# Blocked triangular solve of a gated delta rule: products in wide operations, solved rows kept in PSUM, routing projected alone

**Profile.** One profiled execution on the slowest core, in us unless ns is written; L12 is line 12 of the kernel. 1 busy time (PEld: TensorE's weight loads), 2 busy tenths in 40 slices (PEclk: granted clock), 3 DMA queues, 4 the chain that ended last, 5 costly groups with the idle time before them and its releaser, 6 DMA issues. The chain is left out here.

```text
span 603.2 us, 14797 instructions
## 1 busy us (share of the span) xinstructions
PE 414.5 (69%) x5688; PEld 298.8 (50%) x5688; DVE 496.5 (82%) x1853; ACT 283.9 (47%) x511; POOL 379.5 (63%) x712
## 2 busy tenths in 40 slices
PE   4897395598939889415068998644489625398657
PEld 3775274475716666113026974532466323375527
DVE  4987749437589999979999969899997799999153
ACT  5234533587566656505145648351725442315170
POOL 1663003310469888889898989889898989881000
PEclk9999567598769878857568999677879766889588
DMA  8500000000002481152001000720000000000003
GB/s 194 150 1 1 2 0 1 0 1 3 3 0 73 112 171 39 35 96 47 1 2 37 36 2 2 165 50 1 2 1 1 2 2 2 1 1 1 4 0 136
DMA packets 35414, 20.72 MB, mean 34 GB/s; under 512 B 25616, under 2 KB 31120, under 8 KB 35216
## 3 DMA queue, kind: packets, MB, share of 16 engines
q1 hardware_dynamic: 35344, 19.78, 13.6%
HBM read 11.45 MB, written 8.32 MB: 33 GB/s over the span
## 5 line engine op out<-in xcount | busy, mean ns | idle before, releaser
L1472 DVE TENSOR_TENSOR psum<-psum,arena 128x192 f32<-128x192 f32 (+2 forms) x192 | 81.2, 469 | 0.0
L523 PE MATMUL psum<-hnT,keep 128*128 128x512 f32 x128 | 68.4, 684 | 18.3 <-ACT kqs L755 15.9
L1476 DVE TENSOR_TENSOR arena<-arena,psum 128x192 f32<-128x192 f32 (+2 forms) x192 | 79.5, 454 | 0.0
L1023 POOL TENSOR_TENSOR arena<-arena 128x360 f32<-128x360 f32 (+14 forms) x120 | 70.8, 590 | 9.4
L1022 POOL TENSOR_TENSOR arena<-arena 128x360 f32<-128x360 f32 (+14 forms) x120 | 69.8, 582 | 9.4
L1020 POOL TENSOR_TENSOR arena<-arena 128x360 f32<-128x360 f32 (+14 forms) x120 | 66.7, 556 | 9.4
L620 PEld LDWEIGHTS psum<-keep,gbuf 128*128 128x128 f32 x248 | 58.4, 310 | 16.5 <-issue 7.8
L582 PE MATMUL psum<-sq,keep 128*128 128x512 f32 x48 | 34.5, 885 | 42.4 <-DVE gbuf L1498 42.4
L1436 DVE SCALAR_TENSOR_TENSOR psum<-arena,psum 128x8 f32<-128x8 f32 (+6 forms) x336 | 60.5, 246 | 0.0
L620 PE MATMUL psum<-keep,gbuf 128*128 128x128 f32 x248 | 56.2, 379 | 5.1 <-DVE gbuf L1527 5.1
L523 PEld LDWEIGHTS psum<-hnT,keep 128*128 128x128 f32 x128 | 26.6, 217 | 53.4 <-ACT kqs L755 24.7
(11 more groups left out here) (230 smaller groups left out, 1047.1 us busy)
## 6 DMA issues: line engine op xcount, KB each, us to landing
scratch<-s SPq DMA_DIRECT2D x24, 256.0 KB, 2.8
arena<-scratch SPq DMA_DIRECT2D x24, 256.0 KB, 5.3
arena<-in_xT_dram SPq DMA_DIRECT2D x3, 672.0 KB
out_dram<-h SPq DMA_DIRECT2D x7, 256.0 KB, 2.0
keep<-in_late_dram SPq DMA_DIRECT2D x1, 1453.5 KB, 6.8
arena<-in_early_dram SPq DMA_DIRECT2D x1, 896.0 KB, 4.9
arena<-in_xT_dram SPq DMA_DIRECT2D x1, 588.0 KB
out_dram<-h SPq DMA_DIRECT2D x1, 192.0 KB, 1.9
```

The costliest lines, as they stand in the source:

```text
L523: mm(psum[:, o, :], wproj[1 - w][:, c * 128:(c + 1) * 128], hnT[:, b:b + 4].rearrange("p b j t -> p (b j t)"), start=True, stop=True).then ...
L1023: link(tt(below, below, ar(D30[c % 2] + 2 * LATE * r, (0, r), (1, 2 * LATE)), ALU.mult))
L1472: done(hh, tt(ps(S * hh, (w, a), (1, w)), ps(2 * S + 192 * hh + k * w, (0, a), (1, w)), key(hh, a + k, (1, a), (0, w)), ALU.mult))
L1476: done(hh, tt(col(hh, 0, a), col(hh, 0, a), ps(S * hh, (w, a), (1, w)), ALU.add))
```

**Starting point.**

| | kernel before |
|---|---|
| time, median of 3 runs | 606.87 us (605.43 to 607.81) |
| time of the profiled execution | 604.7 us |
| its span | 603.2 us |
| DVE busy | 496.5 us (82%), 1853 instructions |
| PE busy | 414.5 us (69%) |
| POOL busy | 379.5 us (63%), 712 instructions |
| ACT busy | 283.9 us (47%), 511 instructions |
| mean granted TensorE clock | 0.803 |

**Reference program.**

```python
scores = softmax(h @ Wgate); rw, sel = top_k(scores, 2); rw = rw / rw.sum(-1)
q = l2norm(silu(h @ Wq)); k = l2norm(silu(h @ Wk)); v = silu(h @ Wv)      # 8 heads x 64
beta = sigmoid(h @ Wb); g = -exp(A_log) * softplus(h @ Wa + dt_bias)
def step(S, x):                       # one state per expert, only at tokens that chose it
    S = S * exp(g_t)
    delta = (v_t - k_t @ S) * beta_t
    S = S + outer(k_t, delta)
    return S, (q_t * scale) @ S
core = sum_e w_full[e] * o[e]         # 31 steps
core = rmsnorm(core) * o_norm_weight * silu(h @ Wg)
h = h + core @ Wo
```

**Modification.** In the blocks of DVE's solve, the six products of one row with the rows above it in its block per pair of heads and step become one wide product and one wide sum per head (the product plain, with a broadcast key, instead of a multiply and add with one scalar per partition). The row's scaling by beta and the key's norm leaves the row step: it moves into the keys, and into one multiplication per block at the end. Solved rows stay in PSUM and are not written back; the three of a block that need a decay to its end are multiplied with it from PSUM, and the fourth is used as it is. Both heads share one instruction for the weights, the sums and the decay of the lower rows.

On POOL the four dependent operations of a step stay four, but the decay follows the row's mask without a wait between, the logarithms are made once in one table for both uses, and two helper tables are no longer made; the late rows get one more multiplication per pair. The first pair's keys are made on DVE.

The routing columns are projected alone (32 matmuls of 20 columns after the first four projections of the scores), DVE copies them out of PSUM, and the first pair's values come behind the scores of the third pair. In the tail, the second half of the last output and its norm are ordered differently on PE and ACT. The core of the diff, with "..." where lines are left out:

```diff
-            def first_values():
-                for a, z in FIRST:
-                    o = bank()
...
+            def routes():
+
+                for k in range(2):
+                    for b in range(16 * k, 16 * k + 16):
+                        last = mm(psum[:, PB[k], 20 * (b - 16 * k):20 * (b - 16 * k) + 20], hnT[:, b].rearrange("p j t -> p (j t)"), late_("wr"),
                                   start=True, stop=True, skip_group_check=True)
-                    last.then_inc(bank_filled, 1)
+                    last.then_inc(routes_done, 1)
...
+                if c == 0:
+                    routes()
...
+                part(0, 0, 16).then_inc(core_done, 1)
+                part(1, 0, 8)
+                squares(0, 4)
+                part(1, 8, 16).then_inc(core_done, 1)
+                squares(4, 8)
...
-            first_values()
             scores(0)
             scores(1)
             scores(2, 0)
             scores(2, 1)
+            values(0)
             gates(0)
...
-            first_values()
+            for n in range(2):
+                act.wait_ge(hnT_taken[n], NG // 2)
             scores(0)
             log_and_exp()
             act.wait_ge(routed, 1)
             f(fade[:], gg[:], ACT.Exp).then_inc(fade_made, 1)
+            norm(0, 0)
+            decays(0, 1)
             decays3(0)
-            norms(0)
-            decays(0, 1)
             scored(0, 1)
+            norm(0, 1)
             scored(0, 0)
             scores(1)
...
-            last_inverse(0)
-            last_inverse(1)
+            for i in range(4):
+                last_inverse(i)
             last_squares(1)
-            for i in range(2, 8):
+            for i in range(4, 8):
                 last_inverse(i)
...
+                for b, a, n, w in mine:
+                    m = n if a else n - 1
+                    last = tt(row(b, 0, m), ar(M0 + MASK_AT[b] + (n - 1) * w, (0, 2), (-w, m), (1, w)),
+                              grid(gg, H * TP, 2 * c * TP + a + n - 1, (TP, 2), (-1, m), (0, w)), ALU.mult)
...
+                    for b, a, n, w in mine:
+                        if a:
+                            last = tt(row(b, n - 1 + k), row(b, n - 2 + k), row(b, n - 1 - k), ALU.add)
...
                        grid(minus, 2 * T, r, (T, 2), (1, n), (0, m)), ALU.mult).then_inc(kk_made, 1)
-                pool.wait_ge(kk_made, 3 * c + 2)
-                pool.wait_ge(fade_made, 1)
-                for r, n, d in ((1, 3, 3), (4, 25, 4)):
-                    last = tt(ar(KI0[c % 2] + 4 * r, (4 * T, 2), (4, n), (1, d)), ar(KK0[c % 2] + 33 * r - 1, (992, 2), (33, n), (-1, d)),
-                              grid(fade, H * TP, 2 * c * TP + r, (TP, 2), (1, n), (0, d)), ALU.mult)
...
-                pool.wait_ge(coef_done, 3 * c + 2)
-                link(tt(ar(W30, (2 * LATE, T), (LATE, 2), (1, LATE)), ar(M30, (LATE, T), (0, 2), (1, LATE)),
-                        grid(bk, 4 * T, 2 * T * (c % 2), (1, T), (T, 2), (0, LATE)), ALU.mult))
...
-                    v = ar(G30 + 2 * LATE * r, (1, 2 * LATE))
-                    link(tt(v, v, ar(W30 + 2 * LATE * r, (1, 2 * LATE)), ALU.mult))
+                    v = ar(G30 + 2 * LATE * r, (LATE, 2), (1, LATE))
+                    valued = done(tt(v, v, ar(M30 + LATE * r, (0, 2), (1, LATE)), ALU.mult))
                     if r == 0:
+                        pool.wait_ge(pool_step, valued)
                         break
                     below = ar(G30, (2 * LATE, r), (1, 2 * LATE))
+                    done(tt(below, below, ar(D30[c % 2] + 2 * LATE * r, (0, r), (1, 2 * LATE)), ALU.mult))
+                    pool.wait_ge(pool_step, valued)
                     link(tt(ar(P30, (2 * LATE, r), (LATE, 2), (1, LATE)), ar(G30 + 2 * LATE * r, (0, r), (LATE, 2), (1, LATE)),
                             ar(KK0[c % 2] + 32 * r, (1, r), (992, 2), (0, LATE)), ALU.mult))
                     link(tt(below, below, ar(P30, (2 * LATE, r), (1, 2 * LATE)), ALU.add))
-                    link(tt(below, below, ar(D30[c % 2] + 2 * LATE * r, (0, r), (1, 2 * LATE)), ALU.mult))
...
+                x = xx(ROWS, (1024, 2), (32, T), (1, T - ROWS))
+                link(tt(x, ar(P30, (LATE, 2), (2 * LATE, T), (2, T - ROWS)), ar(P30 + 1, (LATE, 2), (2 * LATE, T), (2, T - ROWS)), ALU.add))
+                tt(x, x, grid(bk, 4 * T, 2 * T * (c % 2), (T, 2), (1, T), (0, T - ROWS)), ALU.mult).then_inc(x3_done, 1)
...
-            dve.wait_ge(bank_free, ends["values", 0])
+            for k in range(2):
+                dve.wait_ge(routes_done, k + 1)
+                last = nc.vector.tensor_copy(rts[:, :, 16 * k:16 * k + 16].rearrange("p c b -> p b c"),
+                                             psum[:, PB[k], 0:320].rearrange("p (b c) -> p b c", c=20))
+            link(last)
...
-                tt(bk[:, c % 2], beta[:, 2 * c:2 * c + 2, 0:T], inv[:, 0], ALU.mult).then_inc(coef_done, 1)
+                    dve.wait_ge(kk_made, 2 * c)
+                tt(minus[:], fade[:, two, 0:T], inv[:, 0], ALU.mult).then_inc(minus_half, 1)
...
                 tt(weigh[:, c % 2].rearrange("p h (t i) -> p h t i", i=2), grid(share, 2 * TP, 0, (0, 2), (2, T), (1, 2)),
...
+                dve.wait_ge(kqs_zero, 1)
+                turn_scores(0, 0)
+                turn_scores(0, 1)
+                dve.wait_ge(turned, 2)
+                norm(0, 0)
+                turn_scores(1, 0)
+                dve.wait_ge(fade_made, 1)
+                dve.wait_ge(beta_done, 1)
+                tt(fade[:], fade[:], beta[:], ALU.mult).then_inc(fade_beta, 1)
+                dve.wait_ge(fade_beta, 1)
+                key_scales(0)
+                dve.wait_ge(coef_done, 2)
+                for r, m in ((1, 15), (16, 30)):
+                    tt(ar(KK0[0] + 32 * r, (992, 2), (32, 15), (1, m)), ar(KQS0 + 64 * r + 1, (2048, 2), (64, 15), (1, m)),
+                       grid(minus, 2 * T, r, (T, 2), (1, 15), (0, m)), ALU.mult).then_inc(kk_made, 1)
+                turn_scores(1, 1)
+                dve.wait_ge(turned, 4)
+                norm(0, 1)
...
+                    return done(nc.vector.tensor_reduce(ps(2 * S + 288, (w // 2, 2 * n), (1, w // 2)),
+                                                        ar(TT0, (w, 2 * n), (2, w // 2), (1, 2)), AX.X, ALU.add))
+
...
+                    return done(tt(xx(33 * a, (1024, 2), (32, n), (1, w // 2)), ps(2 * S + 288, (n * w // 2, 2), (w // 2, n), (1, w // 2)),
+                                   grid(bk, 4 * T, 2 * T * (c % 2) + a, (T, 2), (1, n), (0, w // 2)), ALU.mult))
...
-                link(nc.vector.tensor_copy(ps(2 * S + 384, (1, 4 * T)), weigh[:, c % 2].rearrange("p h x -> p (h x)")))
...
+
+                    def now(hh, r, *dims):
...
+                    def faded(hh, k, *dims):
+                        return ar(FA0 + FADE_AT[-1] * hh + FADE_AT[b] + k * w, *dims, (1, w))
...
                     def value(hh, r):
-                        done(hh, stt(col(hh, r), now(hh, r), bk[:, c % 2, hh, r:r + 1], ar(M0 + MASK_AT[b] + (r - a) * w, (1, w)),
...
-                        x = now(hh, a, r - a)
-                        done(hh, tt(x, x, ar(ST0 + STEP_AT[-1] * hh + STEP_AT[b] + (r - a - 1) * w, (0, r - a), (1, w)), ALU.mult))
-
-                    entered = list(steps_of)
+                        x = now(hh, a, (w, r - a))
...
+                        after(ended[hh] if a else max(ended))
+                        loaded[hh] = done(nc.vector.tensor_copy(now(hh, a, (w, n)), col(hh, a, n)))
+                    if a:
+                        after(max(ended))
+                        whole = done(nc.vector.tensor_copy(ps(3 * S + 384, (48, 2), (1, w)),
+                                                           ar(FA0 + FADE_AT[b] + (2 * n - 2) * w, (FADE_AT[-1], 2), (1, w))))
...
-                        for s in range(r - 1, a - 1, -1):
+                        m = r - a
+                        for hh in range(2):
+                            after(valued[hh])
+                            made[hh] = done(tt(ar(PB0 + 168 * hh, (w, m), (1, w)), now(hh, r, (0, m)), key(hh, r, a, m), ALU.mult))
+                        for hh in range(2):
+                            after(made[hh])
+                            x = now(hh, a, (w, m))
+                            added[hh] = done(tt(x, x, ar(PB0 + 168 * hh, (w, m), (1, w)), ALU.add))
+                        if b and r == top:
+                            after(summed_of)
+                            total = sums(b - 1)
+                        if b and r == top - 1:
+                            after(total)
+                            scales(b - 1)
+                        if a and r == a + 1:
...
-                                if s == r - 1:
-                                    dve.wait_ge(head_step[hh], ready[hh])
-                                k0 = KI0[c % 2] + 4 * T * hh + 4 * r + r - 1 - s
-                                done(hh, stt(now(hh, s), col(hh, r), arena[:, k0:k0 + 1], now(hh, s), ALU.mult, ALU.add))
...
```

(150 more changed lines are left out.)

146 lines of the change are left out of this document (43 added, 103 removed).

**Predicted.** DVE's row steps were taken to set the time, with POOL level beside them. From 606.9 us, 28 for the solves, 6 for the start and 2 for the tail leave about 571; predicted 572 us, 560 to 589.

**Effect.** Change in run time: -4.2%.

The changed kernel takes 580.26 us (median of 4 runs, 577.82 to 585.25), the kernel before 606.15 us in the same comparison. The ratio is 0.9582 with a 95% interval of 0.9511 to 0.9652, so about 26 us are gone. The prediction was 572 us with a range of 560 to 589.

A forecast was written before the change was run, and what follows sets the result against it.

The forecast's parts named there:

- DVE's terms: DVE's row steps in the four solves: an estimated 1.1 us less a block, 28 blocks, 30 us or 7.5 per solve.
- scaling of solved rows: DVE's solve: each scaling of two heads' rows, 0.40 us, becomes a plain product, about 0.1 shorter, four times a block.
- decayed copies: DVE's solve: 1.00 us from SBUF becomes about 0.4 us, with three rows each from PSUM.
- wide products in place of narrow ones: DVE's solve, block 32 wide: twelve one-row products, about 1.9 us, become twelve wide operations, about 1.6 us.
- POOL as a second bound: Solves: POOL runs level with DVE, so cutting DVE alone would be lost; POOL saves an estimated 8 us per solve.
- one term too small: POOL's steps in the solves: each of 120 steps loses two waits of about 78 ns, 18.7 us.
- The waits at the turns: DVE waiting for POOL at three of the four turns, 11.6 us in all, was to stay about the same.
- the start: Before the first solve: routing alone leaves 32 small matmuls and two copies, scores move forward; 6 us gained.
- The tail: Behind the solves: reordering the tail was to gain 2 us.
- The way to slower: POOL's operations do not shorten, DVE's gain becomes waits at the turns, later first values add 6 us: 613 us; slower 0.05.
- The later first values: Part of the slower case: the first values, coming later, delay the first core by some 6 us.

**Why the prediction was right, and where it was 8 us off.**

**The main cause of the 26 us is that the work of DVE (VectorE) in the four solves became shorter, 329 us in place of 362, and that the work of POOL (GpSimd) beside it became shorter too.** From the first copy to the last turn (the transposes that end a solve) the solves took 379.8 us before and 350.3 after. The prediction counted 28 us for them and 29.5 came.

**DVE's terms held.** The prediction counted 30 us of DVE work from three sources, the scaling of solved rows, their decayed copies and wide products in place of narrow ones; 31.0 came from these, 32.6 in all. The largest is the row's scaling: 224 instructions took 35.9 us in the form with a scalar per partition and 22.9 us as plain products (about 11 forecast). With this form put back alone the kernel took 587.4 us, so that form is worth 7 us at the end even where the row stays in PSUM. The decayed copies went from 18.0 to 7.3 us (about 14 forecast, 10.7 came); with the copies made from SBUF again and nothing else undone, the kernel took 589.2 us, 9.0 more. The wide products inside a block went from 53.2 to 45.9 us, as forecast (about 8). These undone parts aren't to be added up: DVE's waits take up part of each. A kernel with the narrow products alone was not run, so the share of the wide ones rests on the traces.

**POOL as a second bound held, with one term too small.** The prediction said that a cut on DVE alone would be lost, and that POOL would keep pace, chiefly because two waits of a step go away. With these waits put back alone the kernel took 592.1 us: 11.8 us more, with DVE's work the same to 0.3 us and DVE's waits 11.3 us longer. The prediction priced the 240 waits by the idle time before the operations behind them, 18.7 us; the steps became about 30 us shorter without them, since the operations now overlap. The waits at the turns, which were to stay at about 11.6 us, fell to 2.1. But waits for ScalarE and for a transfer came up, and DVE's waits in the solves are 21.0 us in all against 18.3. That the solves came out within 1.5 us of the forecast is in part luck: POOL gained more than was counted, and new waits, which were not counted, came in its place.

**The step that failed is the start.** The prediction took 6 us off because "routing alone leaves 32 small matmuls". From the normalised tokens to the first solve the time went up instead, from 55.1 or 56.6 us (two traces of the kernel before) to 59.4. With the old start put back alone the kernel took 575.2 us and this stretch 53.3 us, so the moved routing cost 6 us here where 6 had been counted as gain. Three further traces with the changed start, from kernels that differ in the solves alone, have 57.7 to 59.3 us. What else the change did there, which the prediction left out, took 2 to 3 us off; 1.1 of it lies behind the arrival of the last scores, where DVE now makes the first keys.

Two things were wrong. The matmuls are not small: with 20 columns a pass takes 132 ns at a granted clock of 0.84, with 148 columns 165 ns at 0.78, an estimated 111 against 129 ns at full clock, so that 64 passes save little over 1 us. Likely the load of the 128-column weights, the same in both, sets the pace; no run varied it. The Trainium skill's "TensorE: Matmul & The Clock Gate", section "LDWEIGHTS (loading the stationary operand)", says that a load's time goes by its columns; by its figure a load of 128 columns is an estimated 107 ns, and the trace agrees in kind, with the 111 ns of a pass.

And TensorE's clock is lower in this stage, which is the larger part: the first projections behind the 148-column matmuls ran at a granted clock of 1.00, sixteen passes in 7.0 us; those around the 20-column matmuls at 0.59 and 0.63, that is, part of the time at 1.2 GHz, sixteen in 11.9 us. From the first of these passes to the last score product the changed kernel took 47.0 us at 0.77, with the old start 41.0 us at 0.92; at full clock these are an estimated 36.2 and 37.7 us. So the change did save TensorE work, about 1.5 us, and the lower clock took 7 to 8 us back. Moving the routing ahead of all projections didn't help: its matmuls then took 12.0 us, most of it at 0.50, and the kernel 586.0 us. This is read from the rows; no kernel was run that changed the clock alone, and why it is lower with the routing alone stays open.

**The tail gave 0.4 to 0.7 us instead of 2.** The reordering itself worked: from the start of the last output to the last projection it took 24.8 us against 27.9. But the output began 6.3 us after the start of the last turn instead of 3.7, because TensorE was still at the projection of the last gates, which ends at 537.35 us, 1.9 us after the transposes; in the kernel before it was done 2.2 us ahead of the output. Ahead of its work before that, TensorE had waited 10.1 us for POOL's gates of the pair before (9.0 before). Timeline of PE, first in the kernel before, then in the kernel after:

```profile
558.24 2.20 PE L596 MATMUL psum<-arena,vbuf 32*64 32x32 f32 x188 [2.24 <-DVE arena L1507]
```

```profile
530.32 7.03 PE L561 MATMUL psum<-hnT,keep 128*128 128x512 f32 x16
538.08 2.69 PE L593 MATMUL psum<-arena,vbuf 32*64 32x32 f32 x252 [0.73 <-issue]
```

**The way to slower** (POOL doesn't shorten) was the right danger: with POOL's waits put back the kernel lost 12 us. The later first values, which it put at 6 us, cost nothing in the solves: 350.3 us, and 351.2 with the old start put back.

**What to carry to other kernels.**

Where two engines run level, cut both, and check the second by putting its waits back: here that was worth 12 of 26 us. In chains of small VectorE operations choose the plain two-tensor form and keep one operand in PSUM while GpSimd is at work; here the first was worth 7 us and the second 9. Price a wait between an engine's own operations by what the operations take from start to end without it, not by the idle time alone. Don't price a matmul by its columns where its weight load is as large as ever, and when work ahead of a stage that TensorE sets is moved, look at the granted clock there.

**What the runs showed of the hardware.**

A VectorE product of two SBUF operands took 177 to 1352 ns for 24 to 144 elements while GpSimd was at work on SBUF, and 180 to 306 ns with one operand in PSUM. The Trainium skill's "SBUF — State Buffer", section "SBUF: two separate sides", says that such an instruction and a GpSimd instruction lock a shared pair of ports against each other for their whole length; the trace agrees with it: each of the 28 that took over 310 ns met a GpSimd instruction that had started before it or within 0.01 us of it, and ended 0.04 to 0.17 us after that one's end, while the two that met none took 306 and 309 ns.

The three-operand form with a scalar column costs about 59 ns more from start to start than the plain product (36.2 against 22.9 us for 224), at 8 to 56 elements.

The granted clock of TensorE differed between executions of identical code: 1.00 and 0.76 between 28 and 42 us in two traces of the kernel before, and the work on the tokens ended 3 us apart.

A wait of GpSimd for its own last instruction cost about 125 ns in a chain of its operations (260.5 against 230.6 us for 240 waits), of which 78 ns show as idle time; the rest is overlap of neighbours that the wait prevents.
